# Key projections of the last cross attention, moved from a join phase into the turns of four selective-scan layers

## The chip, the cores and the metric

The kernel runs on one core of one Trainium2 chip. The metric is device time in microseconds, the median of several executions. Engines are named as the profile names them: PE is TensorE, PEld its weight loads, DVE VectorE, ACT ScalarE, POOL GpSimd, SP the engine that only issues transfers here.

## What is computed

A two-layer decoder on 16 sequences of 128 tokens, width 128, all in float32. Cut to what matters here:

```python
x = layernorm(x + mamba(x))            # 4 selective-scan layers, inner width 256, 16 states
x = layernorm(x + cross0(context, x))  # 8 heads
x = layernorm(x + local_ffn(x))
x = layernorm(x + causal(x))
x = layernorm(x + cross1(x, context))  # 16 heads of 64: k, v = split(context @ Wkv)
x = layernorm(x + quantised_mlp(x))

# inside mamba, per layer: for every state n
h[t] = exp(dt[t] * A[n]) * h[t-1] + (dt[t] * u[t]) * B[t, n]
y[t] += h[t] * C[t, n]
```

The keys of `cross1` are `context @ Wk`: 2048 tokens by 256 features times 256 by 1024. They depend on inputs alone, so they can be made at any time before `cross1`.

## The kernel before

The phases follow one another with a barrier of all engines between them: `load_constants`, `mamba_phase`, `join_phase` "mj" (norm and residual), the attention phase `cross0`, `local_phase`, a second join, `causal`, `cross1`, and the quantised MLP.

**Scan layers.** `mamba_phase` handles 4 layers times 4 quads of 4 sequences, that is 16 quads, one after the other. A quad has 32 turns g (16 states times two halves of 128 channels), a turn works on tiles of 128 x 512. Each engine has its own list of instructions, written out turn by turn, and semaphores hold the engines in step:

- ACT makes the decay exp(dt A) (L737), some turns ahead.
- DVE multiplies the input term of even turns (L648) and runs the scan of each turn (L660), with six slots for h.
- POOL multiplies h by C (`m_hc`, L717) and makes the input term of most odd turns (L707). Six slots for `m_hc`.
- PE sums `m_hc` into a PSUM bank with the identity as weights (`summed`, L771), three turns behind. For five odd turns of a quad, 7, 13, 17, 23 and 29, PE also makes the input term (`turned_back`, L787) from tiles that ACT scaled (`m_gT`, L746). It is issued one turn before the scan that reads it.

The output of a quad is closed in turns 3 to 13 of the next one: DVE adds the skip term (L666) to the two sums and gates them (L670) in turn 4, PE projects (L780) in turn 11, DVE adds to R (L685) in turn 13. PE may not start the sums of the new quad before the gate has read the old ones.

Between these lies the preparation of the next quad, placed by the table `AHEAD`, whose keys are turns: transposition (L418) in turn 26, `in` projections (L422) in turns 30 and 31, convolution as eight matmuls (L428) in turns 1 to 6, `xp` (L447) in 12, `bt` (L435) and `dtp` (L451) in 16 and 18, then softplus on ACT and DVE ending with the DVE addition (L537, semaphore `dt_ready`) in turns 25 and 26, POOL's product `m_dtu` (L514) in 27, and its transposition by PE (`dtt`, L441) in 28, kept by ACT (L490) in 29. All these products of PE pass through a ring of two PSUM banks. `ar.fill(pe)` waits until the result before the last one has been read; results are counted in one order for all engines (`order`, `taken`).

SP loads the rows of B and C (`m_rows`, 1 MB per chunk of four turns, four slots) and waits for a chunk's slot to come free; it also loads weights, and in the second quad of the last layer context, `wk` and the weights of `cross0` (`next_weights`).

**The join phase.** `join_phase("mj")` has its own chain of DVE and POOL: statistics, norm, weights, residual, statistics, norm, for 4 quads. Beside it `Keys` makes the keys: 32 items (4 quads by 8 chunks of 128 columns), each two matmuls of 128x512 over the two halves of context (L190), a copy by ACT into `keys_stage` (L194), and a store of 256 KB to DRAM by SP (L198). `keys_stage` holds all 32 items. The second to last phase reads the keys back.

Of the kernel before, what the change touches and what calls it, by code (L numbers as in the profile page):

```python
# [9 lines left out]
F32 = mybir.dt.float32  # L10
# [164 lines left out]
class Keys:  # L175
# [4 lines left out]
    def __init__(self, nc, ctx, weights, context):  # L180
# [3 lines left out]
        self.stored = ctx.enter_context(nc.semaphore("keys_stored"))  # L184
        self.items = [(n, c) for n in range(self.NQ) for c in range(self.NC)]

    def product(self, pe, bank, n, c):
        wk = self.weights.tile[:, :].rearrange("p (k n) -> p k n", k=2)
        for kc in range(2):
            ins = pe.matmul(bank, wk[:, kc, c * P:(c + 1) * P], self.context.tile[:, kc, n * QT:(n + 1) * QT], start=(kc == 0), stop=(kc == 1))  # L190
        return ins

    def keep(self, act, bank, i):
        return act.copy(self.stage[:, i, :], bank)  # L194

    def store(self, sp, i):
        n, c = self.items[i]
        sp.dma_start(self.dram[n, c, :, :], self.stage[:, i, :]).then_inc(self.stored, 16)  # L198

    def wait(self, eng):  # L200
        eng.wait_ge(self.stored, 16 * len(self.items))
# [101 lines left out]
def mamba_phase(nc, k, w_dram, taps_dram, next_weights):  # L303
# [14 lines left out]
    with ExitStack() as ctx:  # L318
# [36 lines left out]
                 "acc_done skipped y_ready back_ready back_done ").split()  # L355
# [43 lines left out]
        fills = lambda w, i: w in ("turn", "in", "xp", "bt", "dtp", "dtt") or (w == "conv" and i % 4 == 0)  # L399
# [13 lines left out]
        def ahead_tensor(pe, ar, w, i, j, to, three):  # L413
# [9 lines left out]
            elif w == "conv":  # L423
# [5 lines left out]
                if tap == 3:  # L429
                    ins.then_inc(q["a_done"], 1)  # L430
            elif w == "bt":
# [21 lines left out]
        def ahead_scalar(act, w, i, j, to, three, quad):  # L453
# [8 lines left out]
            elif w == "gate":  # L462
# [5 lines left out]
                act.preload_act_table_set("natural_log_exp_and_others")  # L468
            elif w == "proj":
# [114 lines left out]
        def all_layers():  # L584
# [6 lines left out]
            for j in range(ahead):  # L591
                for turn in sorted(AHEAD):
                    at = turn if j or turn > GATE else (turn - min(AHEAD)) * (GATE + 2) // (GATE - min(AHEAD))
                    schedule.setdefault(NK * j + at, []).extend((w, i, j) for w, i in AHEAD[turn])
            prepared = lambda g: schedule.get(g, [])
# [8 lines left out]
            with nc.Block(no_gpsimd_drain=True) as block:  # L604
                @block.sync
                def _(sp):
# [3 lines left out]
                    load_late(0)  # L610
                    for chunk in range(2, QUADS * NC):
                        f, m = divmod(chunk, NC)
                        layer, quad = divmod(f, NQ)
# [13 lines left out]
                        load_rows(sp, chunk, f % 2)  # L627
                        if m == NC - 1 and f < ahead:
                            sp.wait_ge(q["a_used"], taken("xp", 0, f))
                            stage_rows(sp, (f + 1) % 2)  # L630
                            sp.wait_ge(q["staged"], 16 * (f + 1))
                    for w in next_weights:
                        w.wait(sp)
                    sp.wait_ge(q["ws_loaded"], 16 * ML)

# [400 lines left out]
def attention_phase(nc, k, d, kind):  # L1036
# [14 lines left out]
    with ExitStack() as ctx:  # L1051
# [56 lines left out]
        def run(quad, now, before, more=False):  # L1108
# [8 lines left out]
            with nc.Block(no_gpsimd_drain=True) as block:  # L1117
                ahead = [] if before else d["ahead"]
                stored = [] if now or kind != "cross0" else [d["stored"]]
                if kind == "cross1" and more or ahead or stored:  # L1120
                    @block.sync
                    def _(sp):
                        for w in stored:
                            w.wait(sp)
# [284 lines left out]
def join_phase(nc, k, tag, normf_dram=None, keys=None, values=None, ahead=()):  # L1409
# [5 lines left out]
    with ExitStack() as ctx:  # L1415
# [14 lines left out]
        with nc.Block(no_gpsimd_drain=True) as block:  # L1430
            @block.sync
            def _(sp):
# [5 lines left out]
                if keys is not None:  # L1438
                    for i in range(len(keys.items)):
                        sp.wait_ge(q["side_used"], i + 1)  # L1440
                        keys.store(sp, i)
# [3 lines left out]
            @block.tensor  # L1445
            def _(pe):
                ring = Ring(ps, tuple(range(8)), q["side_done"], q["side_used"])
                if keys is not None:
                    for n, c in keys.items:
                        keys.product(pe, ring.fill(pe), n, c).then_inc(q["side_done"], 1)  # L1450
                if values is not None:
                    for n, b, half in values.items:
                        values.product(pe, ring.fill(pe), n, b, half).then_inc(q["side_done"], 1)

            @block.scalar
            def _(act):
                ring = Ring(ps, tuple(range(8)), q["side_done"], q["side_used"])
                if keys is not None:
                    for i in range(len(keys.items)):
                        keys.keep(act, ring.take(act), i).then_inc(q["side_used"], 1)  # L1460
# [912 lines left out]
def program(nc, ins, out):  # L2373
    with ExitStack() as ctx:
# [7 lines left out]
        with ExitStack() as middle:  # L2382
            context = Resident(nc, middle, "context", ins["ctx"])
            with ExitStack() as early:
                cross0 = Weights(nc, early, "w0", ins["c0_w"], ins["c0_rows"])
                key_weights = Resident(nc, early, "wk", ins["c1_k"])
                mamba_phase(nc, k, ins["mamba_w"], ins["mamba_taps"], [context, key_weights, cross0])
                masks = Masks(nc, early, ins["mask_t"], ins["mask_r"])
                keys = Keys(nc, early, key_weights, context)
                join_phase(nc, k, "mj", ins["normf"], keys=keys, ahead=[masks])  # L2390
                attention_phase(nc, k, dict(weights=cross0, ahead=[], stored=keys, ctx=context, masks=masks), "cross0")
# [115 lines left out]
```

## Time and profile before

| | us |
|---|---|
| median of 3 runs | 2581.34 (2577.84 to 2582.69) |
| the profiled execution | 2583.34 |
| its span, first to last instruction | 2580.4 |
| scan layers and what prepares them, until | about 1005 |
| join "mj" | 1005.84 to about 1063 |
| mean granted TensorE clock | 0.916 |

Busy shares over the span: PE 80%, DVE 76%, ACT 53%, POOL 49%. They are averages over phases with different limits. The clock of TensorE is given as a share of 2.4 GHz: 1.00 is that level and 0.50 is 1.2 GHz.

### The profile page before, as it was taken

What the parts mean: (1) busy time and instruction counts of PE and PEld (TensorE: products, weight loads), DVE (VectorE), ACT (ScalarE), POOL (GpSimd) and SP (SyncE); (2) the same over time, 40 slices, a digit from 0 to 9 for tenths busy, and PEclk for the clock granted to TensorE, in tenths of its full rate; (3) what the DMA queues carried; (4) which work ended last, traced back from release to release, by engine and by line L of the source; (5) the groups of instructions that cost most, each with busy time, mean ns of one, the idle gap of its engine ahead of it and who ended that gap; (6) DMA issues with size and microseconds to landing.
All of it is one profiled execution on the core that took longest, in us unless ns stands there. A gap on an engine that the chain in (4) does not pass through costs nothing. (4 is left out here: it accounts for less than half of the span.)

```text
span 2580.4 us, 32945 instructions
## 1 busy us (share of the span) xinstructions
PE 2058.2 (80%) x10458; PEld 1315.5 (51%) x10471; DVE 1950.9 (76%) x3701; ACT 1355.7 (53%) x2403; POOL 1269.7 (49%) x1179
## 2 busy tenths in 40 slices
PE   3888888888888888886689998879997899856653
PEld 1333333333333333576366666648886777744442
DVE  3899999999999998264798878537665656667777
ACT  4777777777777763322455555323342334323655
POOL 3999999999999997000865555020001111110001
PEclk8999999999999999987899999988897999978996
DMA  3444444354345443101100000010000001000000
GB/s 121 147 146 136 147 164 145 135 165 144 136 145 198 144 148 108 74 1 28 67 1 1 1 9 7 1 32 1 1 0 21 26 26 30 1 1 1 1 1 17
DMA packets 51666, 172.73 MB, mean 67 GB/s; under 512 B 4912, under 2 KB 6704, under 8 KB 50864
## 3 DMA queue, kind: packets, MB, share of 16 engines
q1 hardware_dynamic: 51504, 170.75, 19.4%
q8 instruction: 79, 1.29, 0.2%
q14 instruction: 83, 0.68, 0.1%
HBM read 160.25 MB, written 10.49 MB: 66 GB/s over the span
## 5 line engine op out<-in xcount | busy, mean ns | idle before, releaser
L717 POOL TENSOR_TENSOR m_hc<-m_h,m_rows 128x512 f32<-128x512 f32 x512 | 650.3, 1291 | 37.2 <-DVE m_h L660 24.5
L771 PE MATMUL m_ps<-m_hc,ident 128*128 128x512 f32 x1024 | 541.6, 637 | 85.0 <-POOL m_hc L717 66.8
L660 DVE TENSOR_TENSOR_SCAN m_h<-m_dA,m_ps 128x512 f32<-128x512 f32 x336 | 398.0, 1201 | 37.5 <-PE m_ps L787 33.2
L771 PEld LDWEIGHTS m_ps<-m_hc,ident 128*128 128x128 f32 x1024 | 182.3, 200 | 337.6 <-POOL m_hc L717 215.4
L737 ACT ACTIVATE m_dA<-m_dt,m_A 128x508 f32<-128x508 f32 x336 | 235.8, 713 | 72.3 <-DVE m_h L660 70.4
L707 POOL TENSOR_TENSOR m_dBu<-m_dtu,m_rows 128x512 f32<-128x512 f32 x176 | 230.5, 1310 | 2.8 <-POOLq L79 2.8
L660 DVE TENSOR_TENSOR_SCAN m_h<-m_ps,m_dBu 128x512 f32<-128x512 f32 x176 | 213.4, 1213 | 0.6 <-POOL m_dBu L707 0.4
L648 DVE TENSOR_TENSOR m_ps<-m_ps,m_rows 128x512 f32<-128x512 f32 x256 | 178.5, 697 | 16.4 <-PEq L79 3.9
L2062 PE MATMUL q_ps<-q_junk,q_bits 128*128 128x256 bf16 x837 | 113.7, 284 | 77.5 <-DVE q_junk L2102 76.7
L948 ACT ACTIVATE cross_prob<-cross_prob 128x516 f32<-128x516 f32 (+1 forms) x96 | 60.7, 632 | 188.1 <-DVE cross_prob L990 188.1
L1281 POOL TENSOR_TENSOR cross_nullpart<-cross_prob,null_v 128x260 f32<-128x260 f32 x64 | 40.5, 633 | 240.1 <-DVE cross_osb L971 142.7
L737 ACT ACTIVATE m_ps<-m_dt,m_A 128x508 f32<-128x508 f32 x176 | 119.8, 680 | 53.1 <-DVE m_h L660 53.1
L2062 PEld LDWEIGHTS q_ps<-q_junk,q_bits 128*128 128x128 bf16 x837 | 74.9, 101 | 110.0 <-DVE q_junk L2102 97.9
L2167 POOL PARTITION_ALL_REDUCE q_most<-q_step x2 | 0.7, 365 | 255.7 <-DVE q_step L2149 255.7
L428 PE MATMUL m_ps<-m_hT,m_convw 128*128 128x512 f32 x256 | 124.4, 591 | 0.0
L1877 POOL TENSOR_TENSOR f_turned<-f_raw,f_tab 128x256 f32<-128x256 f32 x64 | 46.5, 727 | 151.3 <-DVE f_raw L1923 114.6
L1885 POOL TENSOR_TENSOR f_rn<-f_rn,neghalf 128x8 f32<-128x8 f32 x64 | 112.9, 1763 | 5.3
L1701 PE MATMUL f_ps<-f_Wq,f_xT 128*128 128x512 f32 x192 | 104.8, 634 | 5.9 <-DMA f_Wq<-in_f_w 4.4
L112 POOL TENSOR_SCALAR cross_rstd<-cross_mv 128x4 f32<-128x4 f32 x12 | 2.8, 230 | 211.5 <-DVE cross_mv L106 211.3
L980 DVE TENSOR_REDUCE cross_mx<-cross_ps 128x4 f32<-128x512 f32 x96 | 65.8, 685 | 52.1 <-PE cross_ps L900 52.0
L112 POOL TENSOR_SCALAR causal_rstd<-causal_mv 128x4 f32<-128x4 f32 x4 | 0.9, 228 | 209.8 <-DVE causal_mv L106 209.8
L746 ACT ACTIVATE m_gT<-m_dtuT,m_BT 128x128 f32<-128x128 f32 x320 | 101.1, 387 | 0.0
(359 smaller groups left out, 4925.7 us busy)
## 6 DMA issues: line engine op xcount, KB each, us to landing
m_rows<-m_rows_dram SPq DMA_DIRECT2D x128, 1024.0 KB, 5.2
keys_dram<-keys_stage SPq DMA_DIRECT2D x32, 256.0 KB, 2.0
key_halves<-keys_dram SPq DMA_DIRECT2D x64, 128.0 KB, 2.6
m_taps<-in_mamba_taps SPq DMA_DIRECT2D x4, 512.0 KB, 7.8
context<-in_ctx SPq DMA_DIRECT2D x1, 2048.0 KB, 7.9
w_W<-in_c_w SPq DMA_DIRECT2D x1, 2048.0 KB, 12.1
m_Wp<-in_mamba_w SPq DMA_DIRECT2D x4, 443.0 KB, 6.8
f_Wq<-in_f_w SPq DMA_DIRECT2D x2, 768.0 KB, 8.2
```

The source lines that it names most:

```text
L428: ins = pe.matmul(held[0], convw[:, c, tap, :], hT[:, :, tap:tap + T], start=(tap == 0), stop=(tap == 3))
L648: dve.tensor_tensor(term_of(g), ps[:, DTU0_BANK, :], row_of(g, 0), ALU.mult).then_inc(q["dbu0_done"], 1)
L660: dve.tensor_tensor_scan(h[:, g % H_SLOTS, :], decay_of(g), term_of(g), 0.0, ALU.mult, ALU.add).then_inc(q["scan_done"], 1)
L707: pool.tensor_tensor(term_of(g), dtu1[:, f % 2, :], row_of(g, 0), ALU.mult).then_inc(q["dbu1_done"], 1)
L717: pool.tensor_tensor(hc[:, g % 6, :], h[:, g % H_SLOTS, :], row_of(g, 1), ALU.mult).then_inc(q["hc_done"], 1)
L737: act.activation(tokens(decay_of(g))[:, :, 1:T], tokens(dt[:, f % 2, g % MC, :])[:, :, 1:T], ACT.Exp, scale=A[:, f // NQ % 2, g % MC, i // ...
L746: ins = act.activation(gT[:, slot, b, :], dtuT[:, b, :], ACT.Copy, scale=BT[:, f % 2, b, n:n + 1])
L771: pe.matmul(ps[:, g % MC, :], ident[:, :], hc[:, g % 6, :], start=(i < MC), stop=(i >= NK - MC)).then_inc(q["acc_done"], 1)
L980: chain.link(dve.tensor_reduce(mx, s, AX.X, ALU.max))
L1701: return pe.matmul(bank, xT[:, n % 2, tok(b)], wqkv(n // NQ, w), start=True, stop=True)
L1885: pool.tensor_tensor(rn[:, i % 4, :], rn[:, i % 4, :], neghalf[:, 0:H], ALU.pow).then_inc(q["rn_ready"], 1)
L2062: pe.matmul(ranks, ones["bit"][:, :], flags[:, c:c + W], start=(c == 0), stop=False)
```

## The change

The 32 key items leave the join phase and go into the turns of the scan layers.

- **Places.** In quads 1 to 14 one item starts in turn 9 and one in turn 27. In quad 0 there is one, in turn 27, and in quad 15 there are three, in turns 9, 13 and 16. An item is cut in two: `side` takes a bank of the ring and issues the matmul of the first half of context, `side2` in the next turn issues the second and signals. ACT copies it (`keep`) in turn 11 or 29 (15 and 18 for the last two).
- **A wait.** The `side` of turn 27 first waits on PE for `dt_ready` of both halves, which DVE signals in its turn 26.
- **Memory.** `keys_stage` is gone. Results go into the memory of X, four slots of 128 x 512. X is not read in the scan layers. ACT waits before a slot is used again for the store of four items earlier.
- **SP.** It starts context and `wk` before the row chunk 4 of the first quad, rather than in the second quad of the last layer. After the row loads it stores finished items. At the end it waits for all stores and loads X from its input again (1 MB).
- **Join and `cross0`.** The join phase keeps only its own chain and the masks. The wait for stored keys at the end of `cross0` goes.

```diff
 class Keys:
     def __init__(self, nc, ctx, weights, context, stage):
...
-        self.stage = ctx.enter_context(nc.sbuf_tensor("keys_stage", [P, self.NQ * self.NC, QT], F32))
+        self.stage = stage[:, :, :].rearrange("p b c -> p (b c)").rearrange("p (s t) -> p s t", t=QT)
+        self.SLOTS = NB * C // QT
...
     def keep(self, act, bank, i):
-        return act.copy(self.stage[:, i, :], bank)
+        if i >= self.SLOTS:
+            act.wait_ge(self.stored[i % self.SLOTS], 16 * (i // self.SLOTS))
+        return act.copy(self.stage[:, i % self.SLOTS, :], bank)
...
+        SIDE_TURNS = {9: 11, 27: 29}
...
+            elif w == "side":
+                if j < 0:
+                    pe.wait_ge(q["dt_ready"], -MC * j)
...
+                held[0] = ar.fill(pe)
+                side.product(pe, held[0], i, 0)
+            elif w == "side2":
+                side.product(pe, held[0], i, 1).then_inc(q["a_done"], 1)
...
+            elif w == "keep":
+                side.keep(act, given(act, taken("side", i, j)), i).then_inc(q["a_used"], 1)
...
+            places = [(f, t) for f in range(QUADS) for t in (SIDE_TURNS if f < QUADS - 1 else (9, 13, 16)) if f or t == SIDE_WAITS]
...
+                        if chunk == 4:
+                            for w in first_weights:
+                                w.start(sp)
...
                         load_rows(sp, chunk, f % 2)
+                        while put < len(kept_at) and kept_at[put] <= STEPS * (chunk - SLOTS + 1):
+                            sp.wait_ge(q["a_used"], taken("side", put, tags[put]))
+                            side.store(sp, put)
+                            put += 1
...
+                    side.wait(sp)
+                    sp.dma_start(k["X"][:, :, :], x).then_inc(q["x_back"], 16)
...
 def join_phase(nc, k, tag, normf_dram=None, values=None, ahead=()):
...
-                if keys is not None:
-                    for n, c in keys.items:
-                        keys.product(pe, ring.fill(pe), n, c).then_inc(q["side_done"], 1)
```

PE in turns 7 to 16 of a quad in the middle of the scan layers. `m_hc` with `ident` is the sum, `m_Ws,m_y` the output projection, `m_u,m_Wp` is `xp`, `ident,m_gT` an input term. Before:

```order
L771 MATMUL m_ps<-m_hc,ident 128x512
L428 MATMUL m_ps<-m_hT,m_convw 128x512
L771 MATMUL m_ps<-m_hc,ident 128x512 x4
L780 MATMUL m_ps<-m_Ws,m_y 128x128 x8
L771 MATMUL m_ps<-m_hc,ident 128x512
L787 MATMUL m_ps<-ident,m_gT 128x128 x4
L771 MATMUL m_ps<-m_hc,ident 128x512
L447 MATMUL m_ps<-m_u,m_Wp 40x512 x2
```

Now:

```order
L813 MATMUL m_ps<-m_hc,ident 128x512 x3
L191 MATMUL m_ps<-context,wk 128x512
L813 MATMUL m_ps<-m_hc,ident 128x512
L191 MATMUL m_ps<-context,wk 128x512
L822 MATMUL m_ps<-m_Ws,m_y 128x128 x8
L813 MATMUL m_ps<-m_hc,ident 128x512
L829 MATMUL m_ps<-ident,m_gT 128x128 x4
L813 MATMUL m_ps<-m_hc,ident 128x512
L463 MATMUL m_ps<-m_u,m_Wp 40x512 x2
```

Two matmuls of an item now stand before the projection, and everything behind it on PE, the input term of turn 13 among it.

PE in turns 26 to 30 of the same quad; `ident,m_dtu1` is `dtt`. Before:

```order
L418 MATMUL m_ps<-ident,m_xn 128x128 x4
L771 MATMUL m_ps<-m_hc,ident 128x512
L787 MATMUL m_ps<-ident,m_gT 128x128 x4
L771 MATMUL m_ps<-m_hc,ident 128x512
L441 MATMUL m_ps<-ident,m_dtu1 128x128 x4
L771 MATMUL m_ps<-m_hc,ident 128x512 x2
```

Now:

```order
L424 MATMUL m_ps<-ident,m_xn 128x128 x4
L813 MATMUL m_ps<-m_hc,ident 128x512
L191 MATMUL m_ps<-context,wk 128x512
L829 MATMUL m_ps<-ident,m_gT 128x128 x4
L813 MATMUL m_ps<-m_hc,ident 128x512
L191 MATMUL m_ps<-context,wk 128x512
L457 MATMUL m_ps<-ident,m_dtu1 128x128 x4
L813 MATMUL m_ps<-m_hc,ident 128x512 x2
```

The first matmul of the item, with its wait, stands ahead of the input term of turn 29, the second ahead of `dtt`.

## Rows read from the trace of the kernel before

**Rows 1.** Busy time in a stretch: us, PE, PEld, DVE, ACT, POOL, PEclk, DMA share, GB/s.

```profile
500.00:860.00 360.00, 303.30 (x847) 133.12 (x846) 338.31 (x437) 263.66 (x512) 344.52 (x280) 0.95 0.45 156
```

**Rows 2.** Waits of DVE, 100 to 1000 us: total, times, longest.

```profile
DVE m_h L660 <- PE m_ps L787: 32.0, 14, 2.3
DVE m_ps L666 <- PE m_ps L771: 9.6, 10, 3.5
```

**Rows 3.** Timeline of the join and its two ends: start, duration, engine, line, work, [idle before].

```profile
1005.84 55.17 PE L190 MATMUL mj_ps<-context,wk 128*128 128x512 f32 x128 [1.81 <-PEq L79]
...
1031.09 1.11 DVE L119 TENSOR_SCALAR X<-mj_t,mj_mv,mj_rstd 128x128 f32<-128x128 f32 x4 [0.47 <-POOL mj_rstd L114]
...
1063.09 0.09 DVE L1299 MEMSET cross_vo<- 128x32 f32 x1 [30.89 <-PEq L79]
```

**Rows 4.** Timeline, start of `cross0`, DVE on the queries.

```profile
1066.97 0.75 DVE L1353 SCALAR_TENSOR_TENSOR cross_qT<-cross_ps,w_W,mask_row 128x512 f32<-128x512 f32 x1
```

**Rows 5.** Timeline of PE and DVE, turns 7 to 14 of a quad.

```profile
544.39 2.33 DVE L660 TENSOR_TENSOR_SCAN m_h<-m_dA,m_ps 128x512 f32<-128x512 f32 x2 [2.29 <-PE m_ps L787]
...
545.86 3.60 PE L771 MATMUL m_ps<-m_hc,ident 128*128 128x512 f32 x8
...
549.29 1.95 PE L780 MATMUL m_ps<-m_Ws,m_y 128*128 128x128 f32 x16
...
551.93 0.60 PE L787 MATMUL m_ps<-ident,m_gT 128*128 128x128 f32 x4
...
552.64 0.67 DVE L685 TENSOR_TENSOR R<-m_ps,R 128x512 f32<-128x512 f32 x1
...
553.83 2.32 DVE L660 TENSOR_TENSOR_SCAN m_h<-m_dA,m_ps 128x512 f32<-128x512 f32 x2
```

**Rows 6.** Timeline, turns 26 to 30 of the quad before that one.

```profile
516.80 1.02 PE L771 MATMUL m_ps<-m_hc,ident 128*128 128x512 f32 x2
...
518.85 0.67 DVE L537 TENSOR_TENSOR m_dt<-m_dt,m_rl 128x512 f32<-128x512 f32 x1
...
523.00 2.32 DVE L660 TENSOR_TENSOR_SCAN m_h<-m_dA,m_ps 128x512 f32<-128x512 f32 x2
...
524.36 1.11 PE L441 MATMUL m_ps<-ident,m_dtu 128*128 128x128 f32 x4 [4.86 <-POOL m_dtu L514]
...
525.51 0.58 ACT L490 COPY m_dtuT<-m_ps 128x512 f32<-128x512 f32 x1 [3.54 <-PE m_ps L441]
```

**Rows 7.** Single microseconds of three quads, columns as in rows 1.

```profile
171.00:172.00 1.00, 1.00 (x4) 0.45 (x3) 1.00 (x2) 0.30 (x1) 1.00 (x2) 0.99 0.03 12
...
231.00:232.00 1.00, 1.00 (x3) 0.48 (x2) 0.97 (x3) 0.00 (x0) 1.00 (x2) 0.50 0.00 0
...
515.00:516.00 1.00, 0.60 (x2) 0.36 (x3) 1.00 (x2) 1.00 (x5) 1.00 (x2) 1.00 0.00 0
...
523.00:524.00 1.00, 0.00 (x0) 0.00 (x0) 1.00 (x2) 0.00 (x0) 1.00 (x2) 0.50 0.00 0
...
528.00:529.00 1.00, 1.00 (x3) 0.48 (x2) 1.00 (x1) 0.02 (x1) 1.00 (x2) 0.50 0.01 4
...
530.00:531.00 1.00, 1.00 (x4) 0.48 (x3) 1.00 (x2) 0.83 (x2) 1.00 (x2) 1.00 0.00 0
```

**Rows 8.** Timeline of DVE: the scan of turn 7 in other quads.

```profile
128.04 2.33 DVE L660 TENSOR_TENSOR_SCAN m_h<-m_dA,m_ps 128x512 f32<-128x512 f32 x2 [2.29 <-PE m_ps L787]
...
186.96 2.33 DVE L660 TENSOR_TENSOR_SCAN m_h<-m_dA,m_ps 128x512 f32<-128x512 f32 x2 [2.29 <-PE m_ps L787]
...
247.00 2.33 DVE L660 TENSOR_TENSOR_SCAN m_h<-m_dA,m_ps 128x512 f32<-128x512 f32 x2 [2.29 <-PE m_ps L787]
...
900.90 2.33 DVE L660 TENSOR_TENSOR_SCAN m_h<-m_dA,m_ps 128x512 f32<-128x512 f32 x2 [2.28 <-PE m_ps L787]
```

**Rows 9.** DMA issues: KB each, median us from issue to landing.

```profile
m_rows<-m_rows_dram SPq DMA_DIRECT2D x128, 1024.0 KB, 5.2
...
context<-in_ctx SPq DMA_DIRECT2D x1, 2048.0 KB, 7.9
```

More of the change, by code:

```diff
@@ L397, in numbered @@
                 order[item] = len(order) + 1
-        fills = lambda w, i: w in ("turn", "in", "xp", "bt", "dtp", "dtt") or (w == "conv" and i % 4 == 0)
+        SIDE_WAITS = 27
+        SIDE_TURNS = {9: 11, 27: 29}
+        fills = lambda w, i: w in ("turn", "in", "xp", "bt", "dtp", "dtt", "side") or (w == "conv" and i % 4 == 0)
         taken = lambda w, i, j: order[w, i, j]
@@ L594, in all_layers @@
                     schedule.setdefault(NK * j + at, []).extend((w, i, j) for w, i in AHEAD[turn])
+            places = [(f, t) for f in range(QUADS) for t in (SIDE_TURNS if f < QUADS - 1 else (9, 13, 16)) if f or t == SIDE_WAITS]
+            kept_at, tags = [], []
+            for i, (f, t) in enumerate(places[:len(side.items)]):
+                tag = -(f + 1) if t == SIDE_WAITS and f < ahead else 0
+                tags.append(tag)
+                kept_at.append(NK * f + SIDE_TURNS.get(t, t + 2))
+                schedule.setdefault(NK * f + t, []).append(("side", i, tag))
+                schedule.setdefault(NK * f + t + 1, []).insert(0, ("side2", i, tag))
+                last = schedule.setdefault(kept_at[-1], [])
+                last.insert(len(last) if t == 13 else 0, ("keep", i, tag))
             prepared = lambda g: schedule.get(g, [])
@@ L631, in _ @@
                             sp.wait_ge(q["staged"], 16 * (f + 1))
+                    for i in range(put, len(kept_at)):
+                        sp.wait_ge(q["a_used"], taken("side", i, tags[i]))
+                        side.store(sp, i)
+                    side.wait(sp)
+                    sp.dma_start(k["X"][:, :, :], x).then_inc(q["x_back"], 16)
                     for w in next_weights:
@@ L634, in _ @@
                     sp.wait_ge(q["ws_loaded"], 16 * ML)
+                    sp.wait_ge(q["x_back"], 16)
                 @block.vector
@@ L1118, in run @@
                 ahead = [] if before else d["ahead"]
-                stored = [] if now or kind != "cross0" else [d["stored"]]
-                if kind == "cross1" and more or ahead or stored:
+                if kind == "cross1" and more or ahead:
                     @block.sync
                     def _(sp):
-                        for w in stored:
-                            w.wait(sp)
                         for w in ahead:
@@ L1406, in attention_phase, with join_phase @@
         run(last, False, True)
-def join_phase(nc, k, tag, normf_dram=None, keys=None, values=None, ahead=()):
+def join_phase(nc, k, tag, normf_dram=None, values=None, ahead=()):
     X, R, neghalf = k["X"], k["R"], k["neghalf"]
@@ L2386, in program @@
                 key_weights = Resident(nc, early, "wk", ins["c1_k"])
[L2387 removed]
+                keys = Keys(nc, early, key_weights, context, k["X"])
+                mamba_phase(nc, k, ins["mamba_w"], ins["mamba_taps"], [context, key_weights], [cross0], keys, ins["x"])
                 masks = Masks(nc, early, ins["mask_t"], ins["mask_r"])
[L2389 to L2391 removed]
+                join_phase(nc, k, "mj", ins["normf"], ahead=[masks])
+                attention_phase(nc, k, dict(weights=cross0, ahead=[], ctx=context, masks=masks), "cross0")
             causal = Weights(nc, middle, "wa", ins["ca_w"], ins["ca_rows"])
```

31 lines of the change are left out of this document (14 added, 17 removed).

## The prediction

> **What bounds the kernel now.** I read the page first, which says only that PE, DVE, ACT and POOL share the span with 80, 76, 53 and 49%, then stretches of the phases that the change touches.
>
> In the scan layers DVE is busy 338.3 of 360 us and POOL 344.5, ACT 263.7, PE 303.3 [rows 1]. POOL's share is the higher, but the waits say who leads: between 100 and 1000 us DVE waits for PE 32.0 us in 14 places and 9.6 us in 10, and beyond these hardly for anything [rows 2]; its instructions follow each other without a gap. So DVE sets the pace, together with those places where it waits for PE. There is one per quad, at turn 7, always 2.29 us: the scan there needs the input term of turn 7, which PE makes only after sums and convolutions that start when DVE has gated the last quad's output [rows 5, 8]. The 9.6 us are the wait of L666 in turn 4 for the last sum of the old quad.
>
> In the join the keys set the end. DVE finishes X at 1032.20, PE works on items from 1005.84 to 1061.01, and the next phase begins at 1063.09 after DVE was idle for 30.89 us [rows 3].
>
> **The join.** The change takes all 128 matmul records of L190, which are four for each of 32 items, out of this phase, with the copies and stores. What is left is the chain of DVE and POOL, which already ran beside them and ended at 1032.20. From the end of the work of one phase to the first instruction of the next is about 1.05 us here (1061.01 plus the last copy and its store's issue at about 1062.0, then 1063.09). `cross0` would start at 1033.25: 1063.09 - 1033.25 = **-29.8 us**. The masks (1 MB) were issued at the start of the join, and transfers of that size land within 5 to 8 us [rows 9], so they are no new bound. Neither bound is far from it: if copies or stores had slowed the chain of DVE a little, the gain is up to 1 us more; if the masks or a barrier end last, up to 2 us less.
>
> **What PE loses in `cross0`.** Before, PE came to `cross0` after 55 us without a pause, at the full clock: and DVE could form the queries at 1066.97 [rows 4]. Now it has been idle for the whole join. The trace shows what follows idleness: in turn 28 of a quad PE sat idle for 4.86 us waiting for POOL, the granted clock fell to 0.50 (1.2 GHz), stayed there through some 4.9 us of unbroken work until about 529.2, and rose to 1.00 [rows 6, 7]. In another quad `dtt` started at 167.63 and the clock was back by 171, in a third it started at 226.55 and the clock was still at 0.50 at 232 [rows 7]: 3.4 us of slow work to 5.7. At half the clock half of that is lost: 1.7 to 2.9 us, in a stretch where DVE does wait for PE. I take **+2.6 us**, near the upper end because the chain transposition, keys, queries lies wholly in it. The Trainium skill warns of this in "TensorE: Matmul & The Clock Gate", section HAM oscillation: idle gaps between bursts of matmuls send the clock back to the lower level, so that each burst begins cold. The trace agrees, at 0.50 after the idle 4.86 us; by that rule this gain of 29.8 would come with one more cold start, and that is the term just taken.
>
> **An item in turn 27.** One matmul call of 128x512 is two records, and PE needs 0.86 us for it at full clock (the four sums of rows 5, 545.86 to 549.29, are 3.43 us). PE reaches turn 27 when the sum at 516.80 is done, about 517.7, and would wait for the addition of DVE that ends at 519.52 [rows 6]. Queued behind it on PE are the input term of turn 29, a sum, and `dtt`. Worked through: first half until 520.4, input term until 521.0, sum until 521.8, second half until 522.7. The scan of turn 29 starts at 523.00, so it has 2 us in hand; `dtt` waits for POOL until 524.36 anyway. ACT waits for `dtt` for 3.54 us there and the copy of 0.59 us fits in. The 15 items here cost nothing on the path. Bounds for the place: 0, and 2 x 0.86 = 1.72 us if nothing hid them.
>
> They do something else. PE's idle 4.86 us becomes two gaps of 1.8 and 1.6 us. An idle gap of 1.34 us that ends at 515.40 leaves the clock at 1.00, and the one of 4.86 us did not [rows 7]. So I take PE to stay at full clock, to be through its backlog 2.4 us earlier, and the wait of L666 for the last sum to go. Its price is read from the quads: from turn 7 to turn 7 it is 58.92 us without that wait (186.96 - 128.04) and 60.04 with it (247.00 - 186.96) [rows 8]. The 13 periods between 128.04 and 900.90 are 772.86 us, 6.9 more than 13 x 58.92; with the wait in the first quad it is **-7.0 us**. Bounds: 0, if the clock falls all the same, and -7.4.
>
> **An item in turn 9.** Here PE has no idle time: from the gate to turn 21 it works through a backlog without a gap. An item delays all that is behind it by 1.72 us. Behind it are the projection, which ends at 551.24, and the input term of turn 13, which ends at 552.53. DVE adds to R at 552.64 and scans turn 13 at 553.83 [rows 5]: 1.4 and 1.3 us in hand. Delayed, they end at 552.96 and 554.25; with 0.1 us of hand-over DVE starts its addition 0.42 us late and its scan at 554.35, 0.52 us late. The term of turn 17 then just holds, since DVE is itself later. ACT is held at its copy until the second half is done, about 551.2, and works off the delay: the decays it owes are due 3 us later or more. So 0.52 us in each of quads 1 to 14: **+7.3 us**. Bounds: 0, if my hand-over is too pessimistic, and 14 x 1.72 = 24 us, if something that I take to have room has none. In the last quad there is no preparation, PE has pauses, and its three items are free.
>
> **Transfers.** Context and `wk` (3 MB) go ahead of row chunk 4. That is due in turn 15 or 16 of quad 0, some 25 us later, and 2 MB of context took 7.9 us beside rows [rows 9]. The stores (256 KB) stand behind a row load, each with three chunks of slack of about 7.4 us. The reload of X is 1 MB, some 5 us, and starts after turn 18 of the last quad, some 20 us before the phase ends. All of it 0; if the first rows came late, a few us once.
>
> **The sum.** -29.8 + 2.6 - 7.0 + 7.3 = -26.9 us against the profiled execution of 2583.34, that is 2556.4; this execution was 2.0 above the median of 2581.34, so the median becomes **2554.4 us**.
>
> **Rivals.**
>
> 1. *Turn 9 is free.* For it: DVE waits for PE nowhere between turn 8 and turn 30 now. Against: the room of 1.3 us is smaller than 1.72. Then -34.2: 2547.
> 2. *The clock falls in turn 28 all the same.* For it: two gaps instead of one leave PE idle for 3.4 us of 7. Against: gaps of 1.3 us stand in turns 23 to 25 at clock 1.00 [rows 7]. Then -19.9: 2561.
> 3. *Turn 9 costs its whole time.* PE's list is in order, and the backlog delays `xp`, `bt` and `dtp`, from which ACT works without a pause until turn 24. For it: ACT is busy 73% here. Then -29.8 + 2.6 - 7.0 + 24 = -10: 2571.
> 4. *Slower: PE held in turn 27.* `dt_ready` comes from DVE's turn 26, PE is three turns behind, and the term of turn 29 is queued behind the wait. If PE comes out of it later than worked out, each us beyond the 2 in hand falls on the scan in 15 quads and everything closed behind it. The 27 us won elsewhere are used up at 1.8 us per quad, a delay of 3.8 us. With turn 9 at its full price too: -29.8 + 2.6 + 24 + 15 x 1.72 = +22.6: 2604. Against: DVE's addition has its place in the same trace.
> 5. *The change does not do what it says*: the join keeps its length, by the masks or X coming late. Then about 2582.
>
> **Chances.** Forecast 2554 (2549 to 2560) 0.50, rival 1 0.12, rival 2 0.14, rival 3 0.13, rival 4 0.07, rival 5 0.04. The range takes the forecast, the rivals 1 and 2 and most of 3: 2546 to 2570. A measurement of this kernel can tell about 0.2%, 5.2 us, from no change. Faster: 0.50 + 0.12 + 0.14 + 0.13 = 0.89; same 0.04; slower 0.07.
>
> **What would show it.** The join lasts about 28 us instead of 57. DVE's first query tile in `cross0` comes 2 to 3 us later after the phase's start, with the clock at 0.50. The period from turn 7 to turn 7 is 59.4 us in every quad, no L666 waits, the clock stays at 1.00 in turn 28, and a new wait of about 0.5 us stands before R (L685) or the scan of turn 13, for PE. The forecast is wrong if DVE waits for PE in a third place, if ACT's decays (L737) come late, or if DVE waits for `m_rows`.

## The result and the profile after

| | before | after |
|---|---|---|
| median, us | 2579.59 (4 runs) | 2552.69 (4 runs, 2551.46 to 2553.78) |
| profiled execution, us | 2583.34 | 2552.84 |
| its span, us | 2580.4 | 2551.1 |
| mean granted TensorE clock | 0.916 | 0.927 |

The ratio after to before is 0.9899, 95% interval 0.9883 to 0.9915: the change makes the kernel 26.9 us (1.0%) faster by the medians. The forecast was also 26.9 us less, from an earlier median of 2581.34, which gave 2554.4 us.

Where the time went, phase by phase, from marks that both kernels have (start of the work named, us from the start of the span):

| mark | before | after | moved |
|---|---|---|---|
| scan of turn 7, first quad prepared in the loop | 128.04 | 128.19 | +0.15 |
| scan of turn 7, 13 quads later | 900.90 | 903.82 | +2.92 |
| join starts | 1005.84 | 1008.53 | +2.69 |
| `cross0` starts | 1063.09 | 1035.78 | -27.31 |
| phase after `cross0` starts (DVE copies X to R) | 1217.90 | 1191.35 | -26.55 |
| end of the span | 2580.4 | 2551.1 | -29.3 |

So the join gave 30.0 us, the scan layers took 2.7 back and `cross0` 0.8. The last 2.75 us lie in phases that the change does not touch. Over all the profiled executions of this study these phases, whose code is the same in all, took between 1352.6 and 1362.5 us, the longest being the profiled execution before the change, so 2.75 us is within what executions differ by.

The waits of DVE between 100 and 1000 us, after (total, times, longest), which answer to [rows 2]:

```profile
DVE m_h L702 <- PE m_ps L829: 32.0, 14, 2.3
DVE R L727 <- PE m_ps L822: 4.6, 14, 0.3
DVE m_ps L708 <- PE m_ps L813: 1.5, 3, 0.5
```

The wait of turn 7 (now L702) is as it was. The new one, before the addition to R, is there in 14 quads, 0.33 us each. For the wait for the last sum (L708, before L666) the totals of the two windows can't be compared. The 9.6 us in 10 places of [rows 2] hold the close of the last quad, 3.48 and 0.47 us, which after the change lies just past 1000 us (timeline of DVE, before and after, then the waits before from 100 to 996 us):

```profile
997.12 0.76 DVE L666 SCALAR_TENSOR_TENSOR m_ps<-m_u,m_Ws,m_ps 128x512 f32<-128x512 f32 x1 [3.48 <-PE m_ps L771]
```

```profile
1000.67 0.75 DVE L708 SCALAR_TENSOR_TENSOR m_ps<-m_u,m_Ws,m_ps 128x512 f32<-128x512 f32 x1 [3.91 <-PE m_ps L813]
```

```profile
DVE m_ps L666 <- PE m_ps L771: 5.7, 8, 1.0
```

Without the close of the last quad, the wait is down from 5.7 us in 8 places to 1.5 in 3.

The end of the join and the start of `cross0`, after (timeline: start, duration, engine, line, work, [idle before]), against [rows 3, 4]:

```profile
1008.53 0.68 DVE L103 BATCH_NORM_STATS2 mj_stats<-R 128x6 f32<-128x128 f32 x3 [1.02 <-PEq L79]
...
1033.75 1.11 DVE L119 TENSOR_SCALAR X<-mj_t,mj_mv,mj_rstd 128x128 f32<-128x128 f32 x4 [0.48 <-POOL mj_rstd L114]
1035.78 0.09 DVE L1338 MEMSET cross_vo<- 128x32 f32 x1 [0.91 <-PEq L79]
...
1040.98 0.75 DVE L1392 SCALAR_TENSOR_TENSOR cross_qT<-cross_ps,w_W,mask_row 128x512 f32<-128x512 f32 x1
```

DVE now idles for 0.91 us at the barrier instead of 30.89. The first query comes 5.20 us after the start of the phase; before it was 3.88.

The single microseconds, after (us, PE, PEld, DVE, ACT, POOL, PEclk, DMA share, GB/s), first around turn 28, then at the start of `cross0`:

```profile
521.00:522.00 1.00, 0.00 (x0) 0.00 (x0) 1.00 (x2) 0.35 (x1) 0.39 (x1) 1.00 0.81 332
528.00:529.00 1.00, 1.00 (x4) 0.48 (x3) 0.91 (x2) 1.00 (x4) 1.00 (x2) 1.00 1.19 373
530.00:531.00 1.00, 1.00 (x4) 0.47 (x3) 1.00 (x2) 0.88 (x3) 1.00 (x1) 1.00 0.23 94
1036.00:1037.00 1.00, 0.62 (x3) 0.62 (x4) 0.66 (x2) 0.00 (x0) 0.00 (x0) 0.50 0.02 8
1038.00:1039.00 1.00, 1.00 (x3) 0.34 (x2) 0.00 (x0) 0.12 (x1) 0.00 (x0) 0.50 0.00 0
1039.00:1040.00 1.00, 1.00 (x4) 0.52 (x3) 0.00 (x0) 0.00 (x0) 0.00 (x0) 0.94 0.00 0
```

In turn 28, where the clock stood at 0.50 before [rows 7], it is 1.00 throughout. `cross0` now begins at 0.50. The mean of 0.94 between 1039 and 1040 puts the return to 1.00 at about 1039.1.

Turns 26 to 28, after (timeline), against [rows 6]:

```profile
521.44 0.68 DVE L555 TENSOR_TENSOR m_dt<-m_dt,m_rl 128x512 f32<-128x512 f32 x1
...
522.17 1.12 PE L191 MATMUL m_ps<-context,wk 128*128 128x512 f32 x2 [1.71 <-DVE m_dt L555]
...
523.13 0.60 PE L829 MATMUL m_ps<-ident,m_gT 128*128 128x128 f32 x4
...
524.43 1.02 PE L191 MATMUL m_ps<-context,wk 128*128 128x512 f32 x2
...
525.60 2.32 DVE L702 TENSOR_TENSOR_SCAN m_h<-m_dA,m_ps 128x512 f32<-128x512 f32 x2
...
526.98 0.66 PE L457 MATMUL m_ps<-ident,m_dtu 128*128 128x128 f32 x4 [1.53 <-POOL m_dtu L532]
```

The idle 4.86 us of PE are cut into 1.71 and 1.53. The input term of turn 29 ends at 523.73, 1.9 us before the scan that reads it at 525.60.

Turns 9 to 13 of the next quad, after, against [rows 5]:

```profile
550.34 1.02 PE L191 MATMUL m_ps<-context,wk 128*128 128x512 f32 x2
551.20 1.02 PE L813 MATMUL m_ps<-m_hc,ident 128*128 128x512 f32 x2
...
552.06 1.02 PE L191 MATMUL m_ps<-context,wk 128*128 128x512 f32 x2
...
552.92 1.95 PE L822 MATMUL m_ps<-m_Ws,m_y 128*128 128x128 f32 x16
...
554.97 0.69 DVE L727 TENSOR_TENSOR R<-m_ps,R 128x512 f32<-128x512 f32 x1 [0.33 <-PE m_ps L822]
555.56 0.60 PE L829 MATMUL m_ps<-ident,m_gT 128*128 128x128 f32 x4
...
556.25 2.33 DVE L702 TENSOR_TENSOR_SCAN m_h<-m_dA,m_ps 128x512 f32<-128x512 f32 x2
```

From the scan of turn 7 (546.30) to that of turn 13 it is 9.95 us; before it was 553.83 - 544.39 = 9.44 [rows 5]. A quad without a wait for the last sum takes 59.47 us (187.66 - 128.19) instead of 58.92.

The three waits for the last sum that are left lie four quads apart, where the preparation passes to the next layer. There POOL makes the convolution weights of the new layer, before and after the change, and afterwards PE waits for POOL's products (timeline of POOL before, then of POOL and of PE after):

```profile
229.35 2.00 POOL L508 TENSOR_TENSOR m_convw<-m_taps,m_Wp 128x1024 f32<-128x1024 f32 x1
```

```profile
230.62 2.00 POOL L526 TENSOR_TENSOR m_convw<-m_taps,m_Wp 128x1024 f32<-128x1024 f32 x1
...
233.90 2.35 PE L813 MATMUL m_ps<-m_hc,ident 128*128 128x512 f32 x4 [1.15 <-POOL m_hc L759]
```

At 469.22 this product took 2.37 us, and at 708.17 2.00. These quads take 60.22, 60.58 and 60.22 us, the one with the slowest product the longest, and the clock is 1.00 in all three.

### The profile page after: what moved, and what is told of

Read it like the earlier page. It is cut to its first block and busy times, and to the rows that moved or that the text cites. A ratio compares the mean times of both kernels' runs of the same rounds, so it can differ in the third digit from the quotient of the medians.

```text
span 2551.1 us, 32990 instructions
## 1 busy us (share of the span) xinstructions
PE 2023.8 (79%) x10458; PEld 1295.8 (51%) x10471; DVE 1953.4 (77%) x3701; ACT 1355.3 (53%) x2403; POOL 1272.7 (50%) x1179
## 5 line engine op out<-in xcount | busy, mean ns | idle before, releaser
L813 PE MATMUL m_ps<-m_hc,ident 128*128 128x512 f32 x1024 | 520.3, 612 | 89.3 <-POOL m_hc L759 60.1
L702 DVE TENSOR_TENSOR_SCAN m_h<-m_dA,m_ps 128x512 f32<-128x512 f32 x336 | 398.2, 1202 | 37.5 <-PE m_ps L829 33.5
L813 PEld LDWEIGHTS m_ps<-m_hc,ident 128*128 128x128 f32 x1024 | 172.7, 191 | 329.0 <-POOL m_hc L759 213.4
L702 DVE TENSOR_TENSOR_SCAN m_h<-m_ps,m_dBu 128x512 f32<-128x512 f32 x176 | 213.5, 1213 | 0.6 <-POOL m_dBu L749 0.4
## 6 DMA issues: line engine op xcount, KB each, us to landing
context<-in_ctx SPq DMA_DIRECT2D x1, 2048.0 KB, 14.1
```

The lines of the kernel that those rows point to most:

```text
L702: dve.tensor_tensor_scan(h[:, g % H_SLOTS, :], decay_of(g), term_of(g), 0.0, ALU.mult, ALU.add).then_inc(q["scan_done"], 1)
L813: pe.matmul(ps[:, g % MC, :], ident[:, :], hc[:, g % 6, :], start=(i < MC), stop=(i >= NK - MC)).then_inc(q["acc_done"], 1)
```

## The experiments

Twelve kernels ran, each beside runs of the kernel before on the same chip. The first eight and the one with the longer join were run once, so their marks in the trace count for more than their times.

### Which item costs what: items left out by their turn

The key items are made at only some of the places; each made item is stored to as many places of DRAM as it has to stand for. The edit shown is that of the kernel with only the items of turn 27; the second has `!=` in its place. In the third no key is made, and the 32 stores send what lies in X.

```diff
+            places = [(f, t) for f, t in places if t == SIDE_WAITS]
```

> The 17 items of turns 9, 13 and 16 are not made (15 items of turn 27 are, and each is stored to two or three places, so the transfers stay). Marks of the changed kernel: the scan of turn 7 at 128.19 and 903.82 us (775.6 for 13 quads), a clean quad 59.47, the join at 1008.53. Theory: an item in turn 9 costs 0.55 us per quad, all of it at R and the term of turn 13. Then a clean quad is 58.92, 13 quads 768.5, the join begins at about 1000.8, and DVE has no wait before R. Rival: the loss of the loop is spread over both places (PE and ACT simply have more to do); then the clean quad stays above 59.1 and the join begins later than 1003.

> The 15 items of turn 27 are not made (the 17 others are, with all transfers). Theory: they cost nothing and keep the clock up. Without them PE is idle for 4.9 us in turn 28 again, the clock is 0.50 behind it, and the wait of DVE before the skip term (L708) is back in about 8 quads instead of 3: 13 quads take about 780 us instead of 775.6 and the join begins at about 1013, later than with the items although there is less to do. Rival: an item in turn 27 costs its time, or nothing hangs on the clock; then the join begins at 1008.5 or earlier.

> No key is made at all; the 32 stores stay, from X. Theory: the loop is that of the kernel before, 772.9 us for 13 quads and the join at about 1006, which is 2.7 us earlier than in the changed kernel; the join lasts 27.2 us and the whole kernel 2550. It bounds what any place for the items can reach with this loop. Rival: the items' real price is hidden in the variation between executions, and the join begins more than 5 us earlier than in the changed kernel.

| items made in | join starts, us | time, us |
|---|---|---|
| no turn | 1006.49 | 2548.98 |
| turns 9, 13, 16 only | 1014.77 | 2557.26 |
| turn 27 only | 1002.87 | 2544.49 |
| both (the changed kernel) | 1008.53 | 2552.84 |

The items of turn 9 (with the three of the last quad) cost 8.3 us without the others (1014.77 - 1006.49) and 5.7 with them, or 7.4 when the odd quad told of below is taken out. Leaving out the items of turn 27 makes the kernel slower, though it has 15 items less to do: the join starts 6.2 us later (1014.77 against 1008.53). Without the items of turn 9 the same comparison gives 3.6 us (1006.49 against 1002.87), or 5.3 without the odd quad. Without any item the wait for the last sum is back in full, 9.9 us in 10 places (with the close of the last quad, as in [rows 2]). With the items of turn 9 alone it is 5.7 us in 9 places, PE is idle again before `dtt`, and the clock is down behind that (timeline and single microseconds of the kernel without the items of turn 27):

```profile
529.10 1.11 PE L466 MATMUL m_ps<-ident,m_dtu 128*128 128x128 f32 x4 [4.86 <-POOL m_dtu L541]
```

```profile
531.00:532.00 1.00, 1.00 (x3) 0.48 (x2) 1.00 (x2) 1.00 (x3) 1.00 (x2) 0.50 0.98 307
```

One expectation missed here: the join with only the items of turn 27 was expected at 1000.8 and came at 1002.87. One quad of it took 60.62 us instead of 58.93. PE had waited for the gate, and this time the clock fell after it (timeline, then single microseconds of that kernel):

```profile
889.75 1.10 PE L824 MATMUL m_ps<-m_hc,ident 128*128 128x512 f32 x2 [1.89 <-DVE m_y L723]
...
899.08 2.33 DVE L713 TENSOR_TENSOR_SCAN m_h<-m_dA,m_ps 128x512 f32<-128x512 f32 x2 [3.98 <-PE m_ps L840]
```

```profile
889.00:890.00 1.00, 0.25 (x1) 0.28 (x2) 1.00 (x3) 0.62 (x3) 1.00 (x2) 1.00 1.00 229
891.00:892.00 1.00, 1.00 (x2) 0.34 (x1) 0.97 (x3) 0.64 (x1) 1.00 (x2) 0.50 1.02 393
```

The wait at turn 7 is then 3.98 us instead of 2.29, 1.69 us more. That leaves 1002.87 - 1.69 = 1001.2, near what was expected.

### How much room turn 9 has: half an item and two

In the 14 items of turn 9 (not those of the last quad) only the first of the two matmul calls is issued, so that these keys are summed over half of context, or both are issued twice, so that they come out doubled. The edit of the second:

```diff
                 side.product(pe, held[0], i, 0)
+                if i in NINE:
+                    side.product(pe, held[0], i, 0, True)
             elif w == "side2":
+                if i in NINE:
+                    side.product(pe, held[0], i, 1, True)
                 side.product(pe, held[0], i, 1).then_inc(q["a_done"], 1)
```

> In the 14 items of turn 9 only the first matmul call (0.86 us of PE) is issued, so these keys are summed over half of context. Theory of the room: the projection and the term of turn 13 have 1.2 to 1.3 us in hand, so a delay of 0.86 us costs nothing: a clean quad is 58.93 us as in the run without these items, DVE has no wait before R, the join begins about 7.7 us earlier than in the changed kernel. Rival: the price is proportional to the work on PE, a clean quad is 59.2 and the join begins 4 us earlier.

> Each of the two matmul calls of the 14 items of turn 9 is issued twice (3.44 us of PE instead of 1.72), so these keys come out doubled. Theory of the room: beyond 1.2 us every us is paid: DVE waits 0.33 + 1.72 = 2.05 us before R, a clean quad takes 59.47 + 1.72 = 61.2 us, the join begins 24 us later (about 1032.6). Rival: proportional, a clean quad at 60.0 and the join at 1016.

| PE's work per item in turn 9 | clean quad | wait before R | join starts |
|---|---|---|---|
| 0 (items of turn 27 only) | 58.93 | none | 1002.87 |
| 0.86 us | 58.93 | none | 1003.67 |
| 1.72 us (the changed kernel) | 59.47 | 0.33 | 1008.53 |
| 3.44 us | 61.18 | 2.05 | 1032.33 |

The waits of DVE with twice the work:

```profile
DVE m_h L707 <- PE m_ps L834: 33.7, 14, 4.0
DVE R L732 <- PE m_ps L827: 28.7, 14, 2.0
```

From 1.72 to 3.44 us every microsecond of PE is one of the quad (61.18 - 59.47 = 1.71); from 0 to 0.86 it costs nothing. The line 59.47 - 58.93 = 0.54 below 1.72 puts the end of the free room at 1.72 - 0.54 = 1.18 us. The prediction had read 1.3 and 1.4 us off the timeline less 0.1 for the hand-over. The join of the first of the two runs was expected at 1000.8 and came at 1003.67: again one quad of 60.62 us with a wait of 3.98 at turn 7. The kernel with twice the work has one such wait too, so three of the four join starts of the table hold 1.69 us of this kind, and the changed kernel's does not; the clean quads and the waits before R are free of it.

### The wait of turn 7: is it a fixed price?

DVE loses 32.0 us there, before and after. The input term of turn 7 stands in PE's row behind sums and convolutions that wait for the gate, although its own inputs are ready long before. In the next kernel it is issued at the head of turn 3, ahead of these.

```diff
-                        if g + 1 < END and back_of(g + 1):
-                            turned_back(g + 1)
+                        for turn, early in LEAD.items():
+                            if g + early < END and (g + early) % NK == turn:
+                                turned_back(g + early)
...
+        LEAD = {7: 4, 13: 1, 17: 1, 23: 1, 29: 1}
```

> The changed kernel, with the input term of turn 7 issued by PE at the head of turn 3, before the sums that wait for the gate, instead of in turn 6. Theory: the wait of 2.29 us in 14 quads goes, but DVE then reaches R (turn 13) 2.29 us earlier while the projection on PE stays where its backlog puts it: the wait before R grows from 0.33 to about 2.6 us and the time stays within 3 us of 2552. Rival: PE's backlog is not what holds R; then up to 32 us are won (2521).

The wait at turn 7 was gone, and `DVE R` waited instead (waits of DVE):

```profile
DVE R L728 <- PE m_ps L823: 26.0, 14, 1.9
DVE m_ps L709 <- PE m_ps L814: 5.8, 5, 3.9
DVE m_h L703 <- ACT m_ps L780: 4.5, 14, 0.3
```

The quad was 59.0 us instead of 59.47. The wait before R is 1.85 us in each of 14 quads, where 2.6 was expected, and a new one of 0.32 us for ACT stands in each quad before a scan; the join starts at 1005.22 and the time is 2547.85 us, 4 us below 2552 where 3 was the bound. So most of the wait moved: PE's backlog is the cause, and it was only read at another place. The 5.8 us of L709 hold 4.3 of the close of the last quad. The next two move all readers of the backlog: every early input term, and the addition to R by one turn or by two for the first 14 quads.

```diff
+        LEAD = {7: 4, 13: 4, 17: 3, 23: 2, 29: 2}
...
-                        if f >= 0 and i == OUT_AT:
+                        if f >= 0 and i == OUT_AT + 2 * (f < 14):
```

> A candidate: PE issues the input terms of turns 7, 13, 17, 23, 29 earlier by 3, 3, 2, 1, 1 turns than the changed kernel, and DVE adds to R in turn 14 instead of 13 (in quads 1 to 14). Theory: with the wait of turn 7 gone and R out of the way, DVE is paced by its own work and by POOL, which was busy 95.7% of a stretch of 360 us (57 us of a quad of 59.5): a quad of 57.5 to 58.3 us, the join at about 985 to 992, the kernel at 2530 to 2536. Rival: DVE waits for the projection in turn 14 as it did in 13, and a quad stays at 58.9.

> As the run before, with R in turn 15. Theory: another 0.5 us per quad if the wait before R is still there in turn 14. Rival: ACT's copy of the next projection in its turn 15 waits for R by the common count, and holds the decays behind it: slower than with turn 14.

With R one turn later: a clean quad of 57.66 us, join at 993.05 (985 to 992 was expected), 2532.50 us. With two: 57.44, 987.97, 2526.76; a quad gains 0.22 us by it, where 0.5 was expected. The stretch of [rows 1] in the latter:

```profile
500.00:860.00 360.00, 325.07 (x920) 142.73 (x920) 351.64 (x452) 278.89 (x547) 355.99 (x290) 0.98 0.48 161
```

POOL is busy for 355.99 of 360 us, 98.9%, against 344.42 in the changed kernel:

```profile
500.00:860.00 360.00, 310.19 (x899) 134.74 (x898) 338.83 (x435) 269.21 (x521) 344.42 (x280) 1.00 0.47 157
```

DVE is busy for 351.64, 97.7%. From here on it is the work of POOL, or of both, that would have to shrink; no run tests this. In the last quad, which prepares no next one, the input term of turn 13 at four turns' lead made PE wait for a scan, and the projection behind it: 1.96 us before R. The next version keeps the old lead there, for all terms but turn 7.

```diff
+        LAST = {7: 4, 13: 1, 17: 1, 23: 1, 29: 1}
```

> The changed kernel with the transposed input terms issued earlier in PE's row (turn 7 four turns ahead, turn 13 four, 17 three, 23 and 29 two), the addition to R two turns later, and in the last quad, which prepares no next one, only turn 7 four turns ahead and the others one, since there the early term of turn 13 held the last projection (1.96 us of wait before R). My theory: DVE waits for PE 2.3 us less before the scan of turn 7 and 0.3 less before R in each quad; what is given back is 0.2 before the scans of turns 13 to 29. Clean quad 57.4 us instead of 59.47, the wait of 1.96 us in the last quad gone or below 0.6, join at 986 to 988, median 2523 to 2527 against 2552.7 of the changed kernel. Rival: the clean quad is bound by POOL's own work, then the last quad's wait comes out of the end just as well, and only the quads between stay at 57.4: the same time; if instead the wait in the last quad moves to the scans, 2526.8 as before.

Median 2528.18 us (2524.90 to 2535.71, 5 runs), ratio to the kernel before 0.9805, interval 0.9787 to 0.9823; the wait of 1.96 us is gone and the join starts at 985.21, 0.8 us before the range that was expected, while the median lies 1.2 us above its own. It is the first version timed in rounds whose interval lies wholly below that of the change (0.9883 to 0.9915).

### The leads without the change

> The kernel before with the same earlier input terms and the later addition to R (in all quads but the last the addition two turns later), the keys still in the join. My theory: the wait of 2.29 us at turn 7 has nothing to do with the change, it is the order of PE's row, so it goes here too: clean quad 56.8 to 57.2 instead of 58.92, the join 57 us long as before, and 2583.3 less 13 to 15 times 1.8 to 2.1 us gives 2552 to 2560. Rival: without the items in turn 27 PE's clock still falls in turn 28, and with the wait of turn 7 gone its backlog has no room left, so the waits for the sums and for R grow: clean quad above 57.8, 2564 to 2572.

Median 2563.94 us, ratio 0.9943, interval 0.9923 to 0.9964: faster than before by 18.2 us, where the theory said at least 23 and the rival 11 to 19. No quad is free of waits for the last sum: 13 periods take 753.95 us (137.07 to 891.02), 58.0 each, where the theory said 56.8 to 57.2 and the rival above 57.8. The join starts 14.0 us earlier than before (991.85 against 1005.84); the same leads, in the version that has them in the last quad too, moved it by 20.6 us in the changed kernel (987.97 against 1008.53), and there the 13 periods take 750.91 us (137.00 to 887.91). The waits of DVE:

```profile
DVE m_ps L667 <- PE m_ps L772: 13.7, 16, 3.4
DVE R L686 <- PE m_ps L781: 6.1, 2, 3.1
```

and its PE before `dtt`:

```profile
519.40 1.11 PE L442 MATMUL m_ps<-ident,m_dtu 128*128 128x128 f32 x4 [4.22 <-POOL m_dtu L515]
520.31 3.62 PE L772 MATMUL m_ps<-m_hc,ident 128*128 128x512 f32 x4
```

Two sums (four records) take 3.62 us there instead of 1.88 in the changed kernel: half clock after 4.22 us of idleness. So the rival's mechanism is what happens: without the items of turn 27 PE closes every quad cold, and the last sum is late in 14 quads. (The other two of the 16 waits, 3.4 and 0.5 us, are the close of the last quad.) The leads bring 6.6 us less before the join than with the items, though PE has two items less in each quad. The join itself took 58.9 us instead of 57.25, where 57 was expected: PE came to it at 0.50 and stayed there until about 995.2.

### The cold start of `cross0`

PE is given 60 matmul calls of 128x512 on context in the join, whose results nobody uses.

```diff
+                    for i in range(60):
+                        pe.matmul(ps[:, i % 8, :], k["ident"][:, :], warm.tile[:, i % 2, 0:QT], start=True, stop=True)
```

> The changed kernel with 60 matmul calls of 128x512 more on PE in the join, whose results nobody uses, so that PE comes to the first cross attention after work and not after 30 us without any. My theory: the clock is 1.00 at the start of that phase instead of 0.50, the first query tile is ready 1.3 us earlier after the start of the phase (3.9 instead of 5.2 us), its first quad is 1.0 us shorter (32.8 instead of 33.8), and the time is about 1 us less, 2552; the join keeps its 27 us. Rival: the longer start has another cause (DVE or the masks arriving later): then it stays 5.2 and 33.8 whatever the clock.

I had mis-sized the number: 120 records of 0.43 us are 52 us, PE was busy with them until 1061.42, and the join took 54.4 us instead of 27.25. The time was 2572.88 us. The start of `cross0` answers the question all the same: clock 1.00, first query 3.88 us after the start (1062.36 to 1066.24) as before the change, and a first quad of 31.52 us. With 29 calls, on top of the leads:

> The version with all earlier input terms (last quad with the later ones), and 29 matmul calls of 128x512 more on PE in the join, whose results nobody uses; in the run with 60 of them I had mis-sized the number: 60 calls of 0.86 us are 52 us, longer than the 27 us of the join, which therefore grew by 26.5 us; 29 are 25 us and end before DVE has finished X. My theory: the join keeps its 27.3 us, the clock is 1.00 at the start of the first cross attention, the first query tile comes 3.9 us after the start of that phase instead of 6.3, and its first quad, from first copy to the next one, takes 31.5 to 32.8 us instead of 34.4: 2 to 3 us less than the same version without them, 2525 to 2527 by median. Rival: matmuls beside DVE in the join slow DVE's chain, so that the join grows by 1 us or more and takes the gain away.

The start of `cross0` there, DVE's timeline:

```profile
1012.79 0.09 DVE L1341 MEMSET cross_vo<- 128x32 f32 x1 [0.91 <-PEq L79]
...
1016.66 0.75 DVE L1395 SCALAR_TENSOR_TENSOR cross_qT<-cross_ps,w_W,mask_row 128x512 f32<-128x512 f32 x1
...
1045.60 0.43 DVE L1346 COPY cross_xq<-X 128x512 f32<-128x512 f32 x1 [2.68 <-PEq L79]
```

The join kept its length (985.45 to 1012.79, 27.34 us), the clock was 1.00, the first query came after 3.87 us instead of 6.30, and the first quad took 32.69 us instead of 34.41. In the whole time this can't be told: median 2525.47 (2525.18 to 2528.29), ratio 0.9794, interval 0.9781 to 0.9807, which overlaps that of the version without these calls (0.9787 to 0.9823).

One pair says little here, since `cross0` itself varies. All fourteen profiled executions together (us; start to the first query tile, first quad from its copy of X to the next one, whole phase):

| PE in the join | executions | first query | first quad | `cross0` |
|---|---|---|---|---|
| at work (clock 1.00 at the start) | 4 | 3.87 to 3.88 | 31.5 to 32.8, mean 32.4 | 152.4 to 155.3, mean 154.2 |
| idle (clock 0.50 at the start) | 10 | 5.20 to 6.31, mean 5.95 | 33.8 to 34.4, mean 34.3 | 155.5 to 158.3, mean 156.9 |

The two groups do not overlap in any column, though on the whole phase they are only 0.2 us apart. On average a cold start costs 2.1 us on the first query, 1.9 on the first quad and 2.7 on the phase; the profiled execution after the change (5.20, 33.81, 155.57) is the mildest of the ten on the first two.

## Why the prediction was right, and where not

The time came out within 2 us of the forecast. Of its terms the join, turn 9 and the cold start hold; the gain at turn 27 was mis-sized by 2.6 us of its 7.0.

- **The join: right.** Forecast -29.8, measured -30.0. The keys set its end, and the chain of DVE and POOL behind them was all that was left; neither the masks nor the reload of X ended last.
- **Item in turn 9: right.** Forecast 0.52 us in each of 14 quads, +7.3. Measured 0.55 in a clean quad: counted from the scan of turn 7, the addition to R starts 0.42 us later (8.67 instead of 8.25) and the scan of turn 13 0.51 later (9.95 instead of 9.44), as worked out. Over 14 quads that is +7.7. Half an item cost nothing and two cost 1.71 more, so the price is the work that exceeds a room of 1.2 us, as worked out. Rival 1 (free) and rival 3 (the whole 1.72) are out.
- **Items in turn 27: mechanism right, the size too large.** They cost nothing on the path and keep the clock, as forecast; without them the kernel is slower. The step that missed is "the wait of L666 for the last sum to go", priced at -7.0. The 13 periods took 775.63 us, 2.5 more than 13 x 59.47, where before they took 6.9 more than 13 x 58.92: a gain of 4.4. The prediction took the whole 6.9 for the price of the slow clock. But 3.0 of it stand in the three periods in which the preparation passes to the next layer (60.04, 60.02 and 59.67 us), and there 2.6 are left after the change (60.22, 60.58 and 60.22 us against 59.47), with a wait for the last sum of 0.49 us each, at 238.75, 477.71 and 716.31, at clock 1.00. In these quads POOL makes the convolution weights of the new layer, and PE waits for POOL (its lines stand at the end of the result). This is read from the trace; no run moves that product. The other ten periods held 3.9 of the 6.9, and they lost all of it. Rival 2, that the clock falls all the same, is out in turn 28.
- **Cold start of `cross0`: right on average.** Forecast +2.6, with the first query 2 to 3 us late. In the profiled pair it is 0.8 and 1.3: the slow work lasted only from 1036.4 to about 1039.1, 2.7 us, where 3.4 to 5.7 had been read off the quads, and half of 2.7 is 1.4. Over the ten cold and four warm executions it is 2.7 and 2.1. By the Trainium skill, "TensorE: Matmul & The Clock Gate", section HAM oscillation, idle gaps between bursts make every burst begin cold: the trace agrees, 0.50 in all ten here, and 1.00 wherever PE had work in the join.
- **Transfers: right at 0.** Context took 14.1 us and `wk` 16.1 instead of the 7.9 that context took before, a store 5.6, the reload of X 4.9. The waits of the scan layers and the join name none of them.
- **The sum.** By marks of the profiled pair: -30.0 + 7.7 - 4.4 + 0.8, and -0.6 in the stretches before the first and after the last of the 13 periods, is -26.5 at the end of `cross0`. With the mean price of the cold start it would be -24.6. The medians say -26.9, and each comes from four runs that spread over 2.3 and 7.6 us. That they agree with the forecast to a tenth is luck: in the profiled pair the gain at turn 27 was 2.6 us too good, the cold start 1.8 too dear, and the two nearly cancel.
- **Rival 4** (PE held in turn 27): the input term of turn 29 kept 1.9 us in hand, against 2 worked out.

## What to carry to other kernels

In this kernel work put into an engine's idle time was priced by the reader behind it that has the least room, and it cost only what exceeded that room: read for each reader when its input ends and when it starts, then halve and double the work to find the edge. For TensorE idle time was not only free space: filling it with useful work sped up what follows, by the granted clock, and emptying a phase of its work made the next one begin cold. A price that is read as the difference between two quads holds everything in which they differ: see whom the engine that is waited for was itself waiting for, before you put it all down to one cause. A wait that moves, at most of its size, to another place when it is removed at the first, as turn 7's did to R, belongs to a backlog; move all its readers together, until another engine is full.

## What was unexpected of the hardware

- The clock does not fall by the length of the last idle gap alone. PE waits for the gate once per quad, for 1.9 us. In the kernel with half an item the clock fell to 0.50 after that gap at 830.44 and stayed at 1.00 after the same one at 771.51; with only the items of turn 27 it fell after 889.75; in the changed kernel it stayed up after 896.18. One such quad costs 1.69 us, at turn 7. The kernel with twice the work has a wait of 3.98 us there too, once, after the gap that ends at 610.78.
- After the same idle join the clock came back at different times: 3.3 us after the start of `cross0` in the changed kernel, 5.5 us after it in the version with leads (0.75 on average from 1017 to 1019, so at 1018). The price on the first query went from 1.3 to 2.4 us with it. Over the ten cold executions the first query comes half a microsecond later for each microsecond that the clock stays down: 5.20 us with the return at 3.3, 5.98 at 4.9, 6.31 at 5.6 (twice the work in turn 9). So half of the slow work was the price, and its length is what varied; one execution does not measure a cold start.
